# Second router ranks two experts ahead of the other six; mixing steps of two parts overlapped on VectorE

**Trace summary.** How to read it: one execution, slowest core, us unless ns; L and a number is a source line. 1 busy time by engine, 2 the same in 40 slices (tenths; PEclk the granted TensorE clock), 3 DMA queues, 4 the chain that set the end, 5 groups by cost and what they waited for, 6 DMA issues and landing times.

```text
span 1974.2 us, 24868 instructions
## 1 busy us (share of the span) xinstructions
PE 1831.0 (93%) x8393; PEld 1328.3 (67%) x8393; DVE 1401.3 (71%) x2174; ACT 1030.1 (52%) x1553; POOL 318.0 (16%) x239
## 2 busy tenths in 40 slices
PE   6999988988699999999999999969799979999998
PEld 6999845655477777777777777757597645555453
DVE  6778886844589898989898989874646864425251
ACT  3223365312168888888888888862533223423341
POOL 2677887810000000000000000000000100000000
PEclk9999999997799999999999999989899979999999
DMA  9533523261179999999999999982122328999996
GB/s 344 203 106 114 171 23 65 6 170 43 53 288 360 362 355 359 355 364 357 364 351 376 343 376 349 371 319 104 43 86 110 128 113 330 405 384 361 401 370 267
DMA packets 108928, 495.75 MB, mean 251 GB/s; under 512 B 30040, under 2 KB 33752, under 8 KB 64560
## 3 DMA queue, kind: packets, MB, share of 16 engines
q1 hardware_dynamic: 86192, 480.46, 63.1%
q0 software_dynamic: 21216, 14.03, 5.1%
q10 hardware_dynamic: 1440, 0.23, 0.1%
HBM read 478.91 MB, written 18.12 MB: 252 GB/s over the span
## 4 chain that ended last, share of the span: by engine, by line
PE 55%; DMA 14%; DVE 11%; issue 8%; POOL 7%; ACT 3%; ACTq 0%; POOLq 0%; SPq 0%; DVEq 0%
PE bank L363 14%; PE bank L365 13%; PE bank L364 13%; PE bank L2415 7%; POOL sum_of L695 5%; DMA raw<-in_c_fc 4%; DMA raw<-in_w_up 3%; DVE w_lo L358 3%; DMA code_tab<-code_val,cell 2%; POOL code_tab L686 2%; PE bank L2223 1%; ACT w_hi L353 1%; DMA sum_of<-vals,cell 1%; PE bank L2342 1%; DVE w_lo L503 1%
## 5 line engine op out<-in xcount | busy, mean ns | idle before, releaser
L358 DVE TENSOR_TENSOR w_lo<-raw,w_hi 128x1024 fp32r<-128x1024 f32 x616 | 724.0, 1222 | 141.7 <-ACT w_hi L353 138.6
L353 ACT ACTIVATE w_hi<-raw 128x1024 fp32r<-128x1024 f32 x612 | 625.9, 1054 | 338.4 <-PE bank L365 301.5
L363 PE MATMUL bank<-w_hi,hid_hi 128*120 128x512 f32 x512 | 211.3, 413 | 2.8 <-DVE w_lo L358 1.9
L363 PE MATMUL bank<-w_hi,xe_hi 128*120 128x512 f32 x512 | 205.5, 401 | 8.2 <-DVE w_lo L358 5.3
L364 PE MATMUL bank<-w_lo,xe_hi 128*120 128x512 f32 x512 | 202.6, 396 | 0.0
L365 PE MATMUL bank<-w_hi,xe_lo 128*120 128x512 f32 x512 | 202.5, 395 | 0.0
L364 PE MATMUL bank<-w_lo,hid_hi 128*120 128x512 f32 x512 | 202.1, 395 | 0.0
L365 PE MATMUL bank<-w_hi,hid_lo 128*120 128x512 f32 x512 | 201.9, 394 | 0.0
L503 DVE TENSOR_TENSOR w_lo<-raw,w_hi 128x1024 fp32r<-128x1024 f32 (+1 forms) x92 | 98.9, 1098 | 126.2 <-ACT w_hi L498 126.1
L695 POOL DMA_INDIRECT sum_of<-vals,cell x99 | 168.9, 1706 | 36.6 <-issue 28.7
L498 ACT ACTIVATE w_hi<-raw 128x1024 fp32r<-128x1024 f32 (+1 forms) x96 | 90.5, 964 | 158.0 <-DMA raw<-in_w_up 92.1
(11 more groups left out here) (368 smaller groups left out, 2898.1 us busy)
## 6 DMA issues: line engine op xcount, KB each, us to landing
raw<-in_c_fc SPq DMA_DIRECT2D x128, 1024.0 KB, 6.2
raw<-in_c_proj SPq DMA_DIRECT2D x128, 1024.0 KB, 6.6
raw<-in_w_down SPq DMA_DIRECT2D x80, 1024.0 KB, 9.7
raw<-in_w_up SPq DMA_DIRECT2D x40, 1024.0 KB, 10.7
raw<-in_w SPq DMA_DIRECT2D x10, 1024.0 KB, 5.6
raw<-in_wq SPq DMA_DIRECT2D x4, 1024.0 KB, 11.0
raw<-in_wk SPq DMA_DIRECT2D x4, 1024.0 KB, 9.4
wf<-in_wf SPq DMA_DIRECT2D x1, 4096.0 KB, 16.2
```

The lines of the kernel that those rows point to most:

```text
L353: act.activation(w_hi[u % SPL][:], raw[n % RAW][:, u % 2, :], ACT.Copy).then_inc(hi_done, 1)
L358: dve.tensor_tensor(w_lo[u % SPL][:, 0:w], raw[(u // 2) % RAW][:, u % 2, 0:w], w_hi[u % SPL][:, 0:w].bitcast(F32), ALU.subtract).then_inc( ...
L363: pe.matmul(o, lh, rh, start=start, stop=False)
```

**Old kernel.**

- time, median of 3 runs: 1992.8 us (1981.14 to 1999.95)
- the profiled execution's own time: 1975.91 us
- its span: 1974.2 us
- TensorE busy: 1831.0 us (93%)
- VectorE busy: 1401.3 us (71%)
- ScalarE busy: 1030.1 us (52%)
- GpSimd busy: 318.0 us (16%)
- chain that ended last, by engine: PE 55%, DMA 14%, DVE 11%, issue 8%, POOL 7%, ACT 3%
- HBM: 478.91 MB read, 18.12 MB written, 252 GB/s over the span

**Computes.**

```python
# third feed-forward layer: token shift, two mixed inputs
xr = mu_r * x + (1.0 - mu_r) * x_prev
xk = mu_k * x + (1.0 - mu_k) * x_prev
r = jax.nn.sigmoid(jnp.einsum('btc,dc->btd', xr, W_r))
k = jnp.einsum('btc,dc->btd', xk, W_k)
out = r * jnp.einsum('btc,dc->btd', jnp.square(jax.nn.relu(k)), W_v)
...
# fourth feed-forward layer (FFN3 in the kernel): 8 experts, each picks its 48 tokens; 4 groups of 2 experts
logits = xf @ Wr + br
Sm = jax.nn.softmax(logits, axis=-1)
G_t, idx_t = jax.lax.top_k(Sm.T, k)          # k = 384 // 8
G, idx = G_t.T, idx_t.T
tokens = xf[idx]
group = jnp.arange(E) // GS                  # GS = 2
mid = jax.nn.silu(jnp.einsum('keh,ehf->kef', tokens, W_up[group]) + b_up[group])
out = jnp.einsum('kef,efh->keh', mid, W_down) + b_down
y = jnp.zeros_like(xf).at[idx].add(G[..., None] * out)
```

**Modification.** In the mixing, VectorE makes `mix_b` of step i + 1 ahead of `pair_lo` of step i. In the router, the comparisons, the slots and `take` of experts 0 and 1 come first; the gather of the first group is put ahead of the comparisons of the others, which stand between the gather's steps in VectorE's and TensorE's queues. The transpose of the kept probabilities (for the down bias) moves from ahead of `take` to behind the first group's second up chunk, and the first two rounds of `combine` move back by a chunk. `earlier3` and `s_t` get other memory, and SyncE's wait ahead of the eighth weight piece is taken out.

```diff
--- before.py
+++ after.py
@@ -42,6 +42,7 @@
 CELLS = N * N
 TABLE = CELLS + P
 
+CMP_BANK = (0, 3, 1, 2, 4, 5, 6, 7)
 MIX = [(kt, m) for m in range(2) for kt in range(KT)]
 EPS = 1e-5
 BIG = 1e30
@@ -298,10 +299,10 @@
     raw3 = [raw[(PIECE["ffn3"] + i) % RAW] for i in range(RAW)] \
         + [place(f"raw3_{i}", WF + o, [P, 2, D], F32) for i, o in enumerate((0, 8192, 16384))] \
         + [place("raw3_3", PB[2], [P, 2, D], F32)]
-    cmp_t = place("cmp_t", PA[2], [P, 2 * NT, N], F32)
+    cmp_t = place("cmp_t", PA[2], [P, 5, N], F32)
     cmp_r = new("cmp_r", [P, 2, EXPERTS, NT], F32)
-    earlier3 = place("earlier3", PB[2], [P, NT, N], F32)
-    s_t = place("s_t", PB[2] + 4608, [EXPERTS, N], F32)
+    earlier3 = place("earlier3", COUNTS, [P, NT, N], F32)
+    s_t = place("s_t", PB[0] + 9728, [EXPERTS, N], F32)
     tot_sb = new("tot_sb", [P, EXPERTS], F32)
     assert sbuf_at[0] <= nc.sbuf_usable_end, (sbuf_at[0], nc.sbuf_usable_end)
 
@@ -639,8 +640,6 @@
                 sp.wait_ge(lo_done, ffn3.unit(0, 0))
             elif n == RAW:
                 sp.wait_ge(dve_evac, DVE_EVAC.after("agg3"))
-            elif n == SLOTS3 - 1:
-                sp.wait_ge(sem("chosen"), 1)
             ffn3_piece(n)
         sp.wait_ge(ffn3.sem("comb_dve"), 6 * GROUPS + 6)
         sp.dma_start(out.rearrange("(t p) c -> p t c", p=P), x[:]).then_inc(out_done, 16)
@@ -1722,9 +1721,12 @@
                     if 6 * g + j > 1:
                         dve.wait_ge(L.sem("tr_pe"), 6 * g + j - 1)
                     dve.tensor_copy(up_sb[j % 2][:, 0:L.n(j)], bank[j % 2][:, 0:L.n(j)]).then_inc(L.sem("h"), 1)
-                if v == 6:
+                if v == 7 and g == 0:
+                    dve.wait_ge(pe_bank, PE_BANK.after("gT"))
+                    dve.tensor_copy(give_t[0:EXPERTS, :], bank[3][0:EXPERTS, 0:N]).then_inc(L.sem("y"), 1)
+                if v == (8 if g == 0 else 6):
                     add_results(L, g, range(4))
-                if v == 10:
+                if v == (11 if g == 0 else 10):
                     add_results(L, g, range(4, 6))
                 if v == 12 and not last:
                     make_take(L, g + 1)
@@ -1782,17 +1784,23 @@
         for kt in range(1, KT, 2):
             dve.wait_ge(pe_bank, PE_BANK.after("t5", kt + 1))
             dve.tensor_copy(x_turned[:, kt, :], bank[kt][:, 0:N]).then_inc(sem("x_turned"), 1)
-        for kt, m in MIX:
-                i = MIX.index((kt, m))
-                dve.wait_ge(sem("mix_a"), i + 1)
-                if i >= 2:
-                    dve.wait_ge(sem("mix_lo"), i - 1)
-                dve.scalar_tensor_tensor(mix_b[i % 2][:], x_turned[:, kt, :],
-                                         bias_cols[("mu_r", "mu_k")[m]][:, kt:kt + 1], mix_a[i % 2][:],
-                                         ALU.mult, ALU.add).then_inc(sem("mix_b"), 1)
-                dve.wait_ge(sem("mix_hi"), i + 1)
-                dve.tensor_tensor(pair_lo[m][:, kt, :], mix_b[i % 2][:], pair_hi[m][:, kt, :].bitcast(F32),
-                                  ALU.subtract).then_inc(sem("mix_lo"), 1)
+        def mix_this(i):
+
+            kt, m = MIX[i]
+            dve.wait_ge(sem("mix_a"), i + 1)
+            if i >= 2:
+                dve.wait_ge(sem("mix_lo"), i - 1)
+            dve.scalar_tensor_tensor(mix_b[i % 2][:], x_turned[:, kt, :],
+                                     bias_cols[("mu_r", "mu_k")[m]][:, kt:kt + 1], mix_a[i % 2][:],
+                                     ALU.mult, ALU.add).then_inc(sem("mix_b"), 1)
+
+        mix_this(0)
+        for i, (kt, m) in enumerate(MIX):
+            if i + 1 < len(MIX):
+                mix_this(i + 1)
+            dve.wait_ge(sem("mix_hi"), i + 1)
+            dve.tensor_tensor(pair_lo[m][:, kt, :], mix_b[i % 2][:], pair_hi[m][:, kt, :].bitcast(F32),
+                              ALU.subtract).then_inc(sem("mix_lo"), 1)
         lo_upto(unit_of("wr") + 12)
         b = unit_of("wkk")
         for h in range(2):
@@ -1896,26 +1904,40 @@
 
         dve.wait_ge(sem("earlier3_ready"), 1)
         dve.wait_ge(sem("s_t_ready"), 2)
-        for e in range(EXPERTS):
-            dve.wait_ge(pe_bank, PE_BANK.after("cmp", e + 1))
-            for nt in range(NT):
-
-                ins = dve.scalar_tensor_tensor(cmp_t[:, (NT * e + nt) % (2 * NT), :], bank[e][:, 0:N],
-                                               sml["rank"][:, nt, e:e + 1], earlier3[:, nt, :],
-                                               ALU.subtract, ALU.is_gt, accum_out=cmp_r[:, 0, e, nt:nt + 1])
-            link(ins)
-        link(dve.tensor_scalar(cmp_r[:, 1, :, :], cmp_r[:, 0, :, :], float(SLOTS), 1000.0, ALU.is_ge, ALU.mult))
-        dve.tensor_tensor(rank_e[:, 0:EXPERTS, :], cmp_r[:, 0, :, :], cmp_r[:, 1, :, :], ALU.add)
+
+        def count_larger(experts):
+
+            for e in experts:
+                dve.wait_ge(pe_bank, PE_BANK.after("cmp", e + 1))
+                for nt in range(NT):
+                    ins = dve.scalar_tensor_tensor(cmp_t[:, (NT * e + nt) % 5, :], bank[CMP_BANK[e]][:, 0:N],
+                                                   sml["rank"][:, nt, e:e + 1], earlier3[:, nt, :],
+                                                   ALU.subtract, ALU.is_gt, accum_out=cmp_r[:, 0, e, nt:nt + 1])
+                link(ins)
+
+        def ranks_of(lo, hi):
+
+            e = slice(lo, hi)
+            link(dve.tensor_scalar(cmp_r[:, 1, e, :], cmp_r[:, 0, e, :], float(SLOTS), 1000.0, ALU.is_ge, ALU.mult))
+            link(dve.tensor_tensor(rank_e[:, e, :], cmp_r[:, 0, e, :], cmp_r[:, 1, e, :], ALU.add))
+
+        count_larger(range(2))
+        ranks_of(0, 2)
+        make_take(ffn3, 0, first=True)
+        count_larger(range(2, 4))
+        dve.memset(y_sb[:], 0.0)
+        gathered_rows(ffn3, 0)
+        count_larger(range(4, 5))
+        gathered_low(ffn3, 0)
+        count_larger(range(5, EXPERTS))
+        ranks_of(2, EXPERTS)
         link(dve.scalar_tensor_tensor(sml["keep"][:], cmp_r[:, 0, :, :].rearrange("p e t -> p t e"), float(SLOTS),
                                       sml["prob"][:], ALU.is_lt, ALU.mult))
         dve.tensor_copy(by_expert(prob_e), sml["keep"][:]).then_inc(sem("chosen"), 1)
-        dve.wait_ge(pe_bank, PE_BANK.after("gT"))
         dve.wait_ge(sem("chosen"), 1)
-        make_take(ffn3, 0, first=True)
         dve.wait_ge(sem("rows_b_in"), 32)
-        biases_first(ffn3, down_b)
-        gathered_rows(ffn3, 0)
-        gathered_low(ffn3, 0)
+        dve.tensor_copy(y_sb[0:EXPERTS, :], down_b[:])
+        link(dve.memset(give_t[:], 0.0))
         for g in range(GROUPS):
             group_dve(g, last=g == GROUPS - 1)
         add_results(ffn3, GROUPS)
@@ -2419,11 +2441,20 @@
                     ins.then_inc(down_used, 1)
 
             up(0)
-            combine(L, g, range(4))
+            if g:
+                combine(L, g, range(4))
             up(1)
+            if g == 0:
+                pe.wait_ge(sem("chosen"), 1)
+                small_T(sml["keep"], 3)
             turn(0)
-            combine(L, g, range(4, 6))
+            if g == 0:
+                combine(L, g, range(4))
+            else:
+                combine(L, g, range(4, 6))
             up(2)
+            if g == 0:
+                combine(L, g, range(4, 6))
             turn(1)
             down(0)
             up(3)
@@ -2505,13 +2536,18 @@
         small_T(sml["prob"], 1)
         pe.wait_ge(sem("s_t_ready"), 2)
         pe.wait_ge(sem("row_sel_ready"), 1)
-        for e in range(EXPERTS):
-            pe.matmul(bank[e][:, 0:N], row_sel[:, e, :], s_t[:], start=True, stop=True).then_inc(pe_bank, 1)
-        pe.wait_ge(sem("chosen"), 1)
-        small_T(sml["keep"], 2)
+
+        def rows_spread(experts):
+            for e in experts:
+                pe.matmul(bank[CMP_BANK[e]][:, 0:N], row_sel[:, e, :], s_t[:], start=True, stop=True) \
+                    .then_inc(pe_bank, 1)
+
+        rows_spread(range(4))
         pe.wait_ge(sem("nat_lo_done"), 1)
         gather(ffn3, 0)
+        rows_spread(range(4, 6))
         gather_turn(ffn3, 0)
+        rows_spread(range(6, EXPERTS))
         for g in range(GROUPS):
             group_pe(g, last=g == GROUPS - 1)
         combine(ffn3, GROUPS)
```

**Effect.** New time over old: 0.9896, so faster.

The kernel after took 1970.41 us (median of 6 runs, 1965.56 to 1972.19), the kernel before 1989.95 us in the same comparison (6 runs, 1981.14 to 1999.95): ratio 0.9896, 95% interval [0.9862, 0.9929]. It is faster; whether by more than 1% the interval leaves open.

A forecast was written before the change was run, and what follows sets the result against it. The prediction took serial chains of small steps, in the mixing and the router, to hold TensorE. It summed 9 us for the mixing and 7 for the router to 16 us of 1992.8, giving 1977 us, between 1964 and 1989.

The forecast's parts named there:

- the larger chance on a change within 1%: Whole kernel: chance 0.64 for a time within 1%, 0.33 for faster by over 1%, 0.03 for slower by over 1%.
- The mixing, forecast as 9 us: Mixing's 16 steps: the fifth weight unit's split comes 9 us earlier, ending TensorE's 6.46 us wait and most slow clock.
- 9.4 was put as the most: Mixing: VectorE's 0.59 us idle in each of 16 steps goes, at most 9.4 us of its chain.
- The router, forecast as 7 us: Router ahead of FFN3: the first up matmul and all behind it gain about 7 us.
- `take` was to start 12 us sooner: Router: with two experts and their ranks ahead, `take` starts after some 4 us instead of 16.2.
- The comparisons and row spreads: Router: put between the gather's steps, they cost about 3 us again.
- The late splits: FFN3's weight splits behind the last three experts' comparisons: a cost of 1 us.
- The transpose of the kept probabilities: Probability transpose moved from the router into FFN3's up chunks: a cost of 1 us.
- The ring's release, forecast as worth little by itself: Weight piece held for most of 32.82 us: needed only by the first down chunk, so release gains little.
- That FFN3 is set by its weight stream alone: FFN3, alternative case: its weight stream sets it, only the mixing counts, 1984 us; no chance of its own given.

**Why the prediction came close, and which of its terms were off.**

The forecast was 1977 us, 16 us less than before, made of 9 us for the mixing and 7 us for the router; measured were 1970.41 us against 1989.95, 19.5 us less. The main cause of the measured outcome is what it named: two serial chains of small steps that held TensorE became shorter. In the mixing a step went from 1.68 to 1.19 us and TensorE's wait of 6.46 us behind the 16 steps is gone; in the router the matrix `take` starts 3.9 us after the first comparison instead of 16.2. Each part gains by itself: with only the mixing of the change the kernel took 1971.64 us against 1984.59 (ratio 0.994 [0.9919, 0.9961]), with only the router's part 1980.05 (0.9975 [0.9955, 0.9996], just clear of none). The product of the two ratios, 0.9915, lies within the interval of the whole change, [0.9862, 0.9929].

In the profiled executions the stretch from the load of `x` ahead of the third graph layer to FFN3's first weight piece is 8.1 us shorter, and FFN3, from that piece to the output, 6.4 us. The split between the two parts rests on these stretches and not on the times: by the medians the mixing alone gained 13.0 us and the router's part alone 4.5, where their profiles show 8.3 and 8.4. The measured 19.5 us differ from the sum of the stages, 14.5, by 5 us; the spread of the runs of before (1981.14 to 1999.95) doesn't let that be told from nothing. The forecast put the larger chance on a change within 1%; the measured ratio lies just beyond, with an interval that reaches to both sides.

**The mixing, forecast as 9 us: 8.1 to 8.3.** The step that held: VectorE's 0.59 us of idle time in each step goes when the next sum is put ahead of the rest, and TensorE's wait of 6.46 us and the slow clock behind it go with it. A step took 1.68 us before and takes 1.19 now, with VectorE busy from end to end; the 10 us behind the mixing run at a granted clock of 1.00 instead of 0.69. The term was a little too large: a step is shorter by 0.49 us and not by the whole idle time, so VectorE's chain is 16 x 0.49 = 7.8 us shorter, where 9.4 was put as the most. With only the mixing of the change the stretch up to FFN3 shrank from 215.1 to 206.8 us, as in the whole change (207.0).

The Trainium skill, in "TensorE: Matmul & The Clock Gate", section "Wait — 56ns, not 53.3ns?", has back-to-back matmuls of 512 columns start every 426.7 ns at 1.2 GHz and every 215.7 ns at 2.4 GHz. The trace agrees at the low level, with a start every 0.43 us behind a wait; at the high one the rows show 0.23 us, and for this kernel the measurement decides.

**The router, forecast as 7 us: 6.4, by terms of which two were mis-sized.** `take` was to start 12 us sooner: it started 12.3 us sooner after the first comparison. The comparisons and row spreads that now stand between the gather's steps were to cost 3 us: on balance they cost none, as the first up matmul is 12.2 us sooner too. They fit in large part into times in which the other engine worked, for VectorE the gather's matmuls, for TensorE the copy of the gathered rows; two experts' spreads took 1.55 us there. They did delay the transposes, which start 1.4 us after that copy instead of 0.7, but the gather's matmuls ahead of them took about 0.6 us less, because TensorE's clock rose earlier among them. With only the router's part of the change the clock stayed low through the gather, and the first up matmul came 1.2 us later after the first comparison, so that the term being nothing is in part luck with the clock. The late splits were to cost 1 us: that step failed in size, they cost 4.3. The comparisons of the last three experts stand ahead of the first splits in VectorE's queue, so the fifth half piece of weights is split only at 1614.15, some 7 us after the first up matmul (1607.10), TensorE waits 2.48 us for it and goes on at the low clock. With these three comparisons left out (their counts set to zero) the first down matmul came 4.3 us sooner after the first comparison, and FFN3 was 4.4 us shorter in the one execution profiled. The transpose of the kept probabilities was put at 1 us; the trace has 0.82 us for it and a wait of 0.79 us for the copy behind it. About 1.2 us came back, as the first six up matmuls, slow in the kernel before (2.7 us), ran at full clock (1.5 us). The two errors of size, 3 us too much and 3 us too little, cancelled: that the router's sum came out so close is luck.

The loss does not always look like that: with only the router's part of the change the first up chunk itself ran at the low clock for some 6 us, there was no wait for the fifth split, and the first down matmul came 43.8 us after the first comparison, as in the whole change (43.7).

**The ring's release, forecast as worth little by itself: no gain shown.** With the constants moved and SyncE's wait gone, but all ranks first, the ratio was 1.0008 [0.999, 1.0026]. The pieces land sooner into a ring that then stands full, moving 1 GB/s, until up units are split. No run has the new router with that wait left in, so whether its gain needs the release stays open.

**That FFN3 is set by its weight stream alone, so that the router is given back: it isn't.** FFN3 took 429.0 to 435.0 us in the three kernels with the old router and 420.6 to 422.6 us in the two with the new one. The stretch from the first down matmul to the output did not grow where it started sooner: it took 327.0, 328.3 and 331.5 us with the old router, 327.7 and 325.7 with the new one, and 327.7 with three comparisons left out as well. The stream didn't make use of the time ahead of that stretch, as it can't run ahead of the ring: with the wait alone taken out it stood at 1 GB/s for 26.3 us. Behind the first down chunk the stream moves 400 GB/s at a DMA share of 1.02, but TensorE is busy all the time there too, so that this row of the kernel after doesn't tell which of the two sets the stretch (windows: PE, PEld, DVE, ACT, POOL, TensorE's clock, DMA share, GB/s):

```profile
1642.60:1702.00 59.40, 59.40 (x286) 31.46 (x283) 18.91 (x28) 19.05 (x35) 0.00 (x0) 1.00 1.02 400
```

What stays open is the spread: this stretch took 331.5 us with only the mixing of the change, whose FFN3 is that of before (327.0), and the stages ahead of the mixing differ by 13 us among the six profiled executions (the load of `x` is issued between 1324.36 and 1337.43 us). No run here looked for its cause.

**What to carry to other kernels.**

In a loop of two engines that hand each step back and forth, look for the one with a short idle time in every step: putting its part of the next step ahead of the rest of this one takes that idle time away, and the gain counts if a third engine waits for what is queued behind the loop. When a result is computed in two portions, so that the first users can start, look at what the rest stands in front of in the in-order queue: here the comparisons of three experts ahead of the weight splits took back 4.3 us of 12.2. Ask of a transfer held up whether its consumer waits for it: here a hold of 32.82 us could go with no gain, as the ring's next slots came free only by the consumer's work, and it was the consumer that had to start sooner.

**What the runs showed of the hardware.**

Behind a wait of 2.48 us TensorE's granted clock was at the lower of its two levels: the next matmuls started every 0.43 us, from 1615.43 on for some 3 us, while with the comparisons of the last three experts left out the same chunk had no such wait and ran at 1.00 all the way. The wait and the slow starts together make 4.1 us, by an estimate from these rows (2.48 us, and eight matmuls in 3.45 us that take 1.86 us at a start every 0.23 us), of the 4.3 us by which the first down matmul came sooner. A wait right ahead isn't the only case: with only the router's part of the change the chunk's first matmul (1618.05) has no wait of TensorE ahead of it, the gather's matmuls before it started every 0.43 us to the last (granted clock 0.60 from 1603 to 1616.6), and the chunk went on so for 6 us. On the mixing the same as behind the short wait shows larger: 6.46 us of wait, then 10 us at a mean granted clock of 0.69.
